# TensorE's order of work in the first cross-attention: mixing last in a batch, head shares and output projection ahead of the values, four buffers for the turned probabilities

**Trace summary.** How to read it: one execution, slowest core, us unless ns; L and a number is a source line. 1 busy time by engine, 2 the same in 40 slices (tenths; PEclk the granted TensorE clock), 3 DMA queues, 4 the chain that set the end, 5 groups by cost and what they waited for, 6 DMA issues and landing times. The chain is left out here.

```text
span 3386.3 us, 85413 instructions
## 1 busy us (share of the span) xinstructions
PE 2693.0 (80%) x28352; PEld 2164.0 (64%) x28352; DVE 2143.7 (63%) x5953; ACT 1560.1 (46%) x4541; POOL 1588.0 (47%) x2640
## 2 busy tenths in 40 slices
PE   7999999997666049969999999999995776674990
PEld 4666666665555049957778777777784665553770
DVE  4666666665898436646776676776765555774442
ACT  4666666664555013324444344444444556662440
POOL 2545454543577730037777677777732221222007
PEclk9999999999888579979999999999997997886995
DMA  2000000000111546631111111111100000002212
GB/s 90 26 19 25 19 25 19 23 21 2 38 52 49 201 121 174 171 104 34 37 35 29 35 35 30 35 35 30 34 7 1 1 1 8 18 17 107 59 50 74
DMA packets 158458, 159.71 MB, mean 47 GB/s; under 512 B 23456, under 2 KB 137376, under 8 KB 157472
## 3 DMA queue, kind: packets, MB, share of 16 engines
q1 hardware_dynamic: 80432, 70.74, 7.3%
q0 software_dynamic: 20480, 41.98, 4.3%
q10 hardware_dynamic: 57328, 44.19, 4.0%
HBM read 103.35 MB, written 53.48 MB: 46 GB/s over the span
## 5 line engine op out<-in xcount | busy, mean ns | idle before, releaser
L1934 POOL DMA_INDIRECT y_picked<-f_ys,idy x256 | 246.3, 962 | 308.0 <-POOLq L98 265.9
L1801 ACT ACTIVATE y_prob<-y_ps_s,y_mx 128x514 f32<-128x514 f32 x256 | 176.5, 690 | 452.1 <-DVE y_mx L2009 452.1
L2309 POOL DMA_INDIRECT f_xs<-acc,f_idx x256 | 264.2, 1032 | 130.7 <-issue 80.7
L1094 ACT ACTIVATE x_prob<-x_ps_s,x_mx 128x289 f32<-128x289 f32 x512 | 252.4, 498 | 125.1 <-DVE x_mx L1329 124.1
L1615 PEld LDWEIGHTS y_ps_o<-y_v,y_pT 128*128 128x128 f32 x2048 | 250.3, 192 | 59.9 <-issue 42.3
L1615 PE MATMUL y_ps_o<-y_v,y_pT 128*128 128x64 f32 x2048 | 273.6, 277 | 10.9 <-DVE y_om L2102 9.6
L1329 DVE TENSOR_REDUCE x_mx<-x_ps_s 128x2 f32<-128x578 f32 x256 | 193.0, 754 | 80.6 <-PE x_ps_s L896 80.5
L1336 DVE COPY x_pT<-x_ps_t 128x512 f32<-128x512 f32 x256 | 175.8, 687 | 67.2 <-PE x_ps_t L910 62.7
L2009 DVE TENSOR_REDUCE y_mx<-y_ps_s 128x1 f32<-128x514 f32 x256 | 176.0, 688 | 65.9 <-PE y_ps_s L1587 64.0
L1809 ACT ACTIVATE y_pT<-y_ps_t 128x512 f32<-128x512 f32 x256 | 152.8, 597 | 139.0 <-PE y_ps_t L1601 138.8
L1884 POOL TENSOR_TENSOR y_ka<-y_ka,y_ka_sin 128x257 f32<-128x257 f32 x128 | 139.3, 1088 | 129.8 <-DVE y_ka_sin L2019 129.8
(11 more groups left out here) (492 smaller groups left out, 8317.9 us busy)
## 6 DMA issues: line engine op xcount, KB each, us to landing
fe_xg<-f_xs SPq DMA_DIRECT2D x320, 64.0 KB, 2.2
f_ys<-fe_yk ACTq DMA_DIRECT2D x160, 128.0 KB, 2.4
x_ctxT<-ctx_dram SPq DMA_DIRECT2D x32, 514.0 KB, 3.5
y_ctxT<-ctx_dram SPq DMA_DIRECT2D x32, 514.0 KB, 3.6
f_weights<-w_one_dram ACTq DMA_DIRECT2D x1, 10240.0 KB, 29.4
ge_xg<-g_xs SPq DMA_DIRECT2D x72, 64.0 KB, 1.8
g_ys<-ge_yk ACTq DMA_DIRECT2D x72, 64.0 KB, 1.5
f_xs<-acc,f_idx POOLq DMA_INDIRECT x256
```

Source lines behind the costliest of these rows:

```text
L1094: ins = act.activation(prob[:, p, g, :], ps_s[:, gg, 0:KEYS], ACT.Exp, bias=mx[:, p, g:g + 1], accum_out=den[:, s, b, gg:gg + 1])
L1801: ins = act.activation(prob[:, p, :, :], ps_s[:, 2 * p:2 * p + 2, 0:M], ACT.Exp, bias=mx[:, p:p + 1], accum_out=den[:, s, b, p:p + 1])
L1934: pool.indirect_dma_start(out=picked[:, t % 2, k * D:(k + 1) * D], out_offset=None, in_=ys, in_offset=bass.IndirectOffsetOnAxis(ap=idy[:, ...
L2309: pool.indirect_dma_start(out=self.xs, out_offset=bass.IndirectOffsetOnAxis(ap=self.idx[:, t, k:k + 1], axis=0), in_=self.normed[:, t, :], ...
```

**Timings so far.**

- time, median of 3 runs: 3394.55 us (3389.4 to 3397.4)
- the profiled execution's own time: 3388.05 us
- its span in the trace: 3386.3 us
- TensorE matmul busy (PE): 2693.0 us, 80%
- VectorE busy (DVE): 2143.7 us, 63%
- ScalarE busy (ACT): 1560.1 us, 46%
- GpSimd busy (POOL): 1588.0 us, 47%
- 400 to 600 us, in the first cross-attention: PE 181.03, DVE 139.00, ACT 123.19, POOL 100.77 of 200 us

**Computes.**

```python
def _L0_xattn_ref(x, context, qkv_w, kv_y_w, proj_w, proj_b, q_norm_w, k_norm_w):
    B, N, C = x.shape                      # 128, 32, 128
    H, D = (HEADS, HEAD_DIM)               # 16, 8
    scale = D ** (-0.5)
    qkv = (x @ qkv_w.T).reshape(B, N, 3, H, D).transpose(2, 0, 3, 1, 4)
    q, kx, vx = (qkv[0], qkv[1], qkv[2])
    q = rmsnorm(q, q_norm_w)
    kx = rmsnorm(kx, k_norm_w)
    M = context.shape[1]                   # 257
    kv = (context @ kv_y_w.T).reshape(B, M, 2, H, D).transpose(2, 0, 3, 1, 4)
    ky, vy = (kv[0], kv[1])
    ky = rmsnorm(ky, k_norm_w)
    k = jnp.concatenate([kx, ky], axis=2)
    v = jnp.concatenate([vx, vy], axis=2)
    attn = jax.nn.softmax(jnp.einsum('bhnd,bhmd->bhnm', q, k) * scale, axis=-1)
    out = jnp.einsum('bhnm,bhmd->bhnd', attn, v).transpose(0, 2, 1, 3).reshape(B, N, C)
    return out @ proj_w.T + proj_b
```

**Patch.** On TensorE, `mix` of batch b-1 moves from the middle of batch b to its end, behind `key_sums`, just ahead of the next `scores`. `gather` (third batch) and `project` (fourth batch) move ahead of the own-token step and of `values`. `values` moves behind the own-token step. The waits on the drained results of `gather` and `project` move from `key_sums` to `values`, and `y_free` now waits for the logarithm that read the key sums. In a tile's first batch `turn_own` follows `keys`, `key_sums` goes ahead of `turn`, and both mixings come last. The turned probabilities get four buffers in place of two, so that a copy waits for the mixing of one batch further back. VectorE's `combine` and `with_bias` move ahead of the second `maximum`, and GpSimd's `join` moves from the fourth batch to the end of the third. No operation is added or taken away.

```diff
--- before.py
+++ after.py
@@ -834,7 +834,7 @@
         mx, den = sb("mx", 2, 2), sb("den", 2, BT, G)
         prob = sb("prob", 2, 2, KEYS)
         px, pl = sb("px", 2, G, BT, N), sb("pl", 2, G, BT)
-        pT, pxT = sb("pT", 2, 2, MC, P), sb("pxT", G, P)
+        pT, pxT = sb("pT", 4, 2, MC, P), sb("pxT", G, P)
         inv, maskinv, lastinv = sb("inv", BT, G), sb("maskinv", BT, G, HG), sb("lastinv", BT, G, HG)
         om, own, half, summed = sb("om", 2, BT, G, HG, HD), sb("own", BT, HG, N), sb("half", BT, 2, N), sb("summed", BT, N)
         oT, y = sb("oT", 3, BT, N), sb("y", D)
@@ -920,7 +920,7 @@
                 for c in range(MC):
                     for g in range(G):
                         mine = slice(g * GW, (g + 1) * GW)
-                        mm = pe.matmul(ps_o[mine, b, :], v[:, b, c, mine], pT[:, g // 2, g % 2, c, :],
+                        mm = pe.matmul(ps_o[mine, b, :], v[:, b, c, mine], pT[:, b % 2 * 2 + g // 2, g % 2, c, :],
                                        start=(b == 0 and c == 0), stop=False, skip_group_check=True)
                 mm.then_inc(S["mixed"].sem, 1)
 
@@ -951,17 +951,17 @@
                 pe.matmul(ps_x[:, 0:M], w("c_k"), ctxT[:, s, b, :], start=True, stop=True)\
                     .then_inc(S["k_made"].sem, 1)
 
-            def key_sums(t, s, b, spare=None):
-
+            def key_sums(t, s, b):
                 pe.wait_ge(S["k_squared"].sem, S["k_squared"].upto(t, b + 1))
-                if spare:
-                    pe.wait_ge(S[spare[0]].sem, S[spare[0]].upto(spare[1]))
                 if S["v"].given(t, b):
                     pe.wait_ge(S["v"].sem, S["v"].upto(t, b))
                 pe.matmul(ps_y[:, 0:M], same8, kraw2[:, b % 2, :], start=True, stop=True).then_inc(S["kss"].sem, 1)
 
-            def values(t, s, b):
-                pe.wait_ge(S["k_log"].sem, S["k_log"].upto(t, b + 1))
+            def values(t, s, b, spare=None):
+
+                y_free(t, b)
+                if spare:
+                    pe.wait_ge(S[spare[0]].sem, S[spare[0]].upto(spare[1]))
                 for c in range(MC):
                     mm = pe.matmul(ps_y[:, c * D:(c + 1) * D], ctxT[:, s, b, c * P:(c + 1) * P], w("c_v"),
                                    start=True, stop=True)
@@ -972,7 +972,7 @@
                     pe.wait_ge(S["k"].sem, S["k"].upto(t, b + 1))
 
             def y_free(t, b):
-                pe.wait_ge(S["v"].sem, S["v"].upto(t, b + 1))
+                pe.wait_ge(S["k_log"].sem, S["k_log"].upto(t, b + 1))
 
             def turn_x(t):
                 pe.wait_ge(S["normed"].sem, S["normed"].upto(t))
@@ -1031,8 +1031,14 @@
                         turn(t, s, 2 * b - 1)
                     elif prev:
                         turn(t - 1, n, UN - 1)
-                    if one:
-                        values(*one)
+                    if b >= 2 and prev:
+                        if one:
+                            y_free(one[0], one[2])
+                        if b == 2:
+                            gather(t - 1)
+                        else:
+                            project(t - 1)
+                        spare_y = ("o_parts", t - 1) if b == 2 else ("with_bias", t - 1)
                     if nxt:
                         x_free(one[0], one[2])
                         if b == 0:
@@ -1043,27 +1049,23 @@
                             own_sums(t + 1)
                         else:
                             own_values(t + 1, n)
-                    if b:
-                        mix(t, s, b - 1)
-                    elif prev:
-                        turn_own(t - 1, n)
+                    if one:
+                        values(*one, spare=spare_y)
                     if two:
                         keys(*two, spare=spare_x)
-                    if b == 3 and prev:
-                        if one:
-                            y_free(one[0], one[2])
-                        project(t - 1)
-                        spare_y = ("with_bias", t - 1)
-                    if b == 0 and prev:
+                    if b:
+                        turn(t, s, 2 * b)
+                        if two:
+                            key_sums(*two)
+                        mix(t, s, b - 1)
+                        continue
+                    if prev:
+                        turn_own(t - 1, n)
+                    key_sums(*two)
+                    turn(t, s, 0)
+                    if prev:
                         mix(t - 1, n, BT - 1)
                         mix_own(t - 1, n)
-                    if b == 2 and prev:
-                        y_free(one[0], one[2])
-                        gather(t - 1)
-                        spare_y = ("o_parts", t - 1)
-                    turn(t, s, 2 * b)
-                    if two:
-                        key_sums(*two, spare=spare_y)
 
             def finish():
                 t, s = TILES - 1, 1
@@ -1288,8 +1290,6 @@
                         sum_heads(t - 1)
                     if b == 3 and nxt:
                         norm_own(t + 1)
-                    if b == 3 and prev:
-                        join(t - 1)
                     if one:
                         own_keys(*one)
                     if b == 3 and nxt:
@@ -1305,6 +1305,8 @@
                         spread(t - 1, 1, lastinv, "last_scaled", "o_made", "spread_last")
                     if b == 1:
                         spread_values(t, s)
+                    if b == 2 and prev:
+                        join(t - 1)
                     keep(t, s, 2 * b + 1)
 
             def finish():
@@ -1331,9 +1333,9 @@
 
             def keep_pT(t, s, u):
                 dve.wait_ge(S["turned"].sem, S["turned"].upto(t, u + 1))
-                if S["mixed"].given(t, u // 2):
-                    dve.wait_ge(S["mixed"].sem, S["mixed"].upto(t, u // 2))
-                dve.tensor_copy(pT[:, u % 2, :, :, :], ps_t[:, :].rearrange("p (g c n) -> p g c n", g=2, c=MC))\
+                if S["mixed"].given(t, u // 2 - 1):
+                    dve.wait_ge(S["mixed"].sem, S["mixed"].upto(t, u // 2 - 1))
+                dve.tensor_copy(pT[:, u % 4, :, :, :], ps_t[:, :].rearrange("p (g c n) -> p g c n", g=2, c=MC))\
                     .then_inc(S["pT"].sem, 1)
 
             def keep_own(t):
@@ -1435,6 +1437,10 @@
                         keep_pT(t, s, 2 * b - 1)
                     elif prev:
                         keep_pT(t - 1, n, UN - 1)
+                    if b == 2 and prev:
+                        combine(t - 1, n)
+                    if b == 3 and prev:
+                        with_bias(t - 1)
                     maximum(t, s, 2 * b + 1)
                     if b == 0 and prev:
                         keep_own(t - 1)
@@ -1442,14 +1448,10 @@
                         keep_qk(t + 1)
                     if one:
                         keep_values(*one)
-                    if b == 3 and prev:
-                        with_bias(t - 1)
                     if b == 0 and prev:
                         invert(t - 1, n)
                     if b == 1 and more:
                         moments(t + 2)
-                    if b == 2 and prev:
-                        combine(t - 1, n)
                     keep_pT(t, s, 2 * b)
                     if b == 3 and more:
                         norm_x(t + 2)
```

**After the run.** Slower: a run takes 2.3% more time than it did.

The changed kernel takes 3474.52 us (median of 4 runs, 3472.05 to 3477.96) against 3395.98 us before (4 runs): 79 us more, ratio 1.0234, 95% interval 1.0214 to 1.0253. That is slower, at the very top of the range given.

A forecast was written before the change was run, and what follows sets the result against it. TensorE's list was taken as the limit in the first cross-attention, busy 181.03 of 200 us. The batch terms made 2.0 us a tile, 62 us over 31 tiles, taken as 55: 3450 us, range 3408 to 3475.

The forecast's parts named there:

- The main mechanism: First cross-attention: TensorE idles early in each batch until keys are scaled, 2.0 us after scores begin; filler moved later is lost.
- the term for a tile's first batch: First batch: the own step waits behind only one turn, and the squares hold up the key sums; +0.65 us.
- The second batch: Second batch of a tile: the same waits as in the first, squares holding up the key sums; +0.55 us.
- The fourth: Fourth batch: projection a short filler, values wait for the bias, square later, mixing still behind the key sums; +0.7 us.
- The third: Third batch: head shares fill the wait for keys, but combining delays the second maximum, exponential and square; +0.1 us.
- The discount of the sum from 62 to 55 us: Over 31 tiles: the replayed 62 us taken as 55, as some waits would overlap better than replayed.
- the four buffers remove a wait that hardly existed: Turned probabilities: four buffers remove only a wait that was hardly there; no size given.
- The way to the other side: Mixing before scores gives VectorE and ScalarE 0.64 us more per batch, keys scaled earlier; about 3350 us; faster 0.14.

**Why the prediction had the direction and missed the size.**

The main cause of the 79 us is TensorE's new order, which leaves it without work where it waits for VectorE and ScalarE. Its busy time stayed (2693.0 and 2690.3 us), its idle time in the first cross-attention grew. In a tile of 27.03 us in place of 24.29, TensorE's order in the first batch is 1.63 us: put back alone, it brought the kernel from 3474.52 to 3426.33 us. The mixing at the end of the other three batches is 0.83 us more: with it put back too, the ratio to the kernel before was 1.0031. The rest of the reordering is 0.28 us. The last two depend on each other: moved to the end in the kernel before, with the four buffers, the mixing cost about 1.8 us a tile in the tiles that kept the full clock, and with the early head shares and what moves with them it costs less.

The prediction replayed TensorE's list by hand, batch by batch, with the waits of the new order.

- The main mechanism held. The prediction said that TensorE is the limit there, that its idle sits early in each batch because the shared PSUM bank is free only 2.0 us after the scores begin, and that a filler moved behind this stretch is lost. After the change the keys are scaled at the same 2.0 us, and the wait for them grew from 0.24 to 0.47 us in the fourth batch and from 0.41 to 0.85 us in the first. With the mixing back in the middle of three batches the changed kernel had a ratio of 1.0175 in place of 1.0234 to the kernel before, and the stage was 25.8 us shorter in the trace.
- The step that failed is the term for a tile's first batch: forecast at +0.65 us, measured at +1.65 us. The missing 1.00 us is 31 us over 31 tiles, more than the whole miss of 24.5 us on the total. The replay looked at the waits of the turned tokens and the square, and left out one: the key sums write the bank in which the values lie, and must wait until VectorE has copied them. In VectorE's list that copy stands behind the copy of the turned own probabilities, and the change moved their turning behind the keys. Values made at 410.98 us were copied at 413.00 us, and TensorE idled 1.21 us. With the two copies exchanged on VectorE the first batch fell from 8.01 to 7.30 us and the ratio to the kernel before was 1.0191; with TensorE's old order in that batch, 6.36 us and 1.0103. So 0.71 us of the missing 1.00 us is this crossed pair of orders. The other 0.29 us was not taken apart; with the copies exchanged TensorE still waited 0.85 us for the scaled keys, 0.24 us for the copied tokens and 0.42 us for the square in that batch.
- The second batch, forecast at +0.55 us, came to +0.54, but not by the path named for it, so the hit is partly luck. The prediction let the square hold up the key sums there; in the trace they waited for nothing, and the batch grew by the waits for the scaled keys (0.69 us in place of 0.27) and for the copied own queries and keys (0.43 in place of 0.31). The fourth, +0.7, came to +0.77. The third, +0.1, came to -0.22: the head shares, 1.9 us long, do fill the wait for the keys, as forecast, and the later square held the key sums up by only 0.23 us. This term had the wrong sign, by 0.3 us a tile.
- The discount of the sum from 62 to 55 us, for waits that would overlap better, had no row behind it and went the wrong way: the stage grew by 87.7 us.
- That the four buffers remove a wait that hardly existed was right: alone they gave a ratio of 1.0005 (0.9996 to 1.0014).
- The way to the other side, that the mixing before the scores would let VectorE and ScalarE clear their lists and scale the keys earlier, did not occur: scaling stands behind the first maximum in VectorE's list, and that waits for the scores. VectorE only idled longer ahead of that maximum, 1.55 us in place of 0.87 us in the fourth batch.

The Trainium skill (Perfetto Trace Analysis, Optimization Strategy) advises to look at the gaps of the limiting engine and to find for each what blocks it and which instruction frees it. The trace bears this out: the gap of 1.21 us is freed by the copy of the values, and exchanging that copy with the one ahead of it took 0.71 us off the batch.

Open is what the late values, the early head shares and projection, and the moves on VectorE and GpSimd that go with them cost or give each by itself; they were run together only, at 0.28 us a tile with the mixing in the middle (ratio 1.0031, 1.0021 to 1.0042).

**What to carry to other kernels.**

Where an engine is 90% busy and its idle sits behind one recurring event, an instruction's place counts by whether it lies before or after that event: 0.64 us of work moved from the wait to a stretch without one cost 0.17 to 0.51 us a batch in the changed kernel, and about 0.6 us a batch when nothing else but the buffers was changed. So a move has no price of its own: other fillers in the same stretch can cover for it. When a step moves on one engine, read the list of every engine that serves it: here a copy that nobody moved began to block the next one, because what it waited for had moved behind it. A replay must go through all the waits of each step, also those on shared PSUM banks, and a sum from it should not be rounded down without a row.

**What the runs showed of the hardware that was not expected.**

The granted clock of TensorE can fall during unbroken work. In the kernel before with only the mixing moved to the end and the four buffers it needs, the granted clock was 1.00 up to 426.40 us, 0.72 in the next 0.6 us and 0.50 (1.2 GHz) until 430 us, although TensorE had been busy without a gap since 424.67 us; the longest idles ahead of that were 0.75 us and, in the batch before, 0.88 us. The third batch of a tile took 8.88 us by the median in place of 7.12, and 7.69 us in a tile that kept the clock. In the changed kernel an idle of 1.21 us a tile went along with a granted clock of 1.00 through the whole first cross-attention. The Trainium skill (TensorE: Matmul & The Clock Gate, What's actually happening) describes a gate that throttles an idle array and is released by activity. The trace does not bear that out as the whole story: the fall came in the middle of work, and a tile earlier the same steps behind the same idle of 0.75 us ran at the full clock (turning, key sums and mixing in 1.95 us in place of 3.30). What set it off was not tried.
